# A state-space layer and three later layers: products moved to GpSimd, paired scans, and the later layers as a pipeline of tiles

## What was changed

In layer A GpSimd makes three of the four products with C and VectorE the fourth; they are made in place, in four buffers that hold the scanned states. VectorE makes the diagonals of B. Two states are scanned in one instruction of 1,024 elements: the first decay of the second state is zero, and its carried state enters as two one-column matmuls (a high and a low part in bfloat16) into the PSUM column where it starts. The conversions of weights are issued while the first two chunks run, the input tiles are loaded ahead of them, and the diagonals for the convolution are made after the first layernorm.

Layers B, C and D become one list of stages per tile of 128 rows, without barriers between them: statistics on VectorE by bn_stats, coefficients on GpSimd by a power of -1/2, normalisation on ScalarE, transposes on TensorE, the addition of the residual on GpSimd. Layer B's second half writes both operands of the attention for both sequences into SBUF, the weights of B and D stay in SBUF, and in the attention the scores of the next block of queries are interleaved with the products of this one. The front of layer D's first chunk runs in the last attention.

```diff
@@ order of layer A
     def lagging(self, P):
         if P % 2 == 0 and P >= 2:
             j, dc, p = self.unpair(P - 2)
-            out += [("cmul", j, dc, p // 2), ("carry", j, dc, p // 2)]
+            out += [("carry", j, dc, p // 2), ("cmul" if p // 2 == NQUAD - 1 else "pmul", j, dc, p // 2)]
...
-        out.append(("scan", j, dc, p, 0))
+        out.append(("scan", j, dc, p))
         out += [st for st in lag if st[0] != "gate"]
-        out.append(("scan", j, dc, p, 1))
@@ TensorE, terms of B
         if P >= 2:
-            t.wait_ge(*self.scan.nth(2 * (P - 1)))
-        for tb in range(NSUB):
-            for h in range(2):
-                col = (tb * NST + 2 * p + h) * 128
-                inst = t.do.matmul(self.PS[2 * (P % 2) + h][:, tb * 128:(tb + 1) * 128], self.tile128(self.AWT[g % 2], tb),
-                                   self.ADG[j % 2][:, col:col + 128], start=True, stop=True)
+            t.wait_ge(*self.scan.nth(P - 1))
+        t.wait_ge(*self.inject.ready(j, dc))
+        for h in range(2):
+            bank, n = self.PS[2 * (P % 2) + h], 2 * p + h
+            for tb in range(NSUB):
+                col = (tb * NST + n) * 128
+                inst = t.do.matmul(bank[:, tb * 128:(tb + 1) * 128], self.tile128(self.AWT[g % 2], tb), self.ADG[j % 2][:, col:col + 128],
+                            start=True, stop=tb > 0 or h == 0)
+                if tb == 0 and h:
+                    for part in range(2):
+                        c = part * NST + n
+                        t.do.matmul(bank[:, 0:1], self.IDEN[:], self.AINH[g % 2][:, c:c + 1], start=False, stop=part == 1)
@@ VectorE, the scan
-        v.do.tensor_tensor_scan(out=self.tile512(self.AH[Q % 2], n % 4), data0=self.AA[(2 * P + h) % 8],
-                                data1=self.PS[2 * (P % 2) + h][:], initial=self.HST[:, dc * 16 + n:dc * 16 + n + 1],
+        if Q >= 4 and p % 2 == 0:
+            v.wait_ge(*self.mm.ready("ysum", *self.unquad(Q - 4)))
...
+        v.do.tensor_tensor_scan(out=self.AH[Q % 4][:, p % 2 * 1024:p % 2 * 1024 + 1024], data0=self.AA[P % 4],
+                                data1=self.PSB[P % 2][:], initial=self.HST[:, n:n + 1], op0=ALU.mult,
@@ the product with C
+    def c_product(self, lane, j, dc, k):
+        Q = self.quad(j, dc, k)
+        lane.wait_ge(*self.scan.ready(j, dc, 2 * k + 1))
+        lane.wait_ge(*self.state.ready(j, dc, k))
+        lane.wait_ge(*self.cbd[k].ready(j, k))
+        return lane.do.tensor_tensor(out=self.AH[Q % 4], in0=self.AH[Q % 4], in1=self.ACB[:, k * 2048:(k + 1) * 2048], op=ALU.mult)
@@ conversions of weights
+    def pool_casts(self, stage, j, dc, last=NQUAD - 1):
+        if stage == "ucopy" and j == 0 and dc % 4 == 3:
...
+        if stage == "carry" and last == NQUAD - 1 and j == 0:
+            if dc < 4:
+                self.pool_cast("wout", self.wout_p, self.w_out, dc)
...
@@ layer B, what one turn of the pipeline holds
+        for T in range(n + 4):
+            f = T + 7
...
+            if T < n:
+                out.append(("base", T))
+            if f < n:
+                out += [("fstat", "B", f), ("fmath", "B", f)]
...
+            if 0 <= T - 2 < n:
+                out += [("cstat", T - 2), ("cmath", T - 2)]
+            if 0 <= T - 3 < n:
+                out += [("cdir", T - 3)]
@@ coefficients of a layernorm, on GpSimd
+    def pool_coef(self, kind, k):
...
+        g.do.tensor_tensor(out=st[:, 16:16 + n], in0=st[:, 14:14 + n], in1=self.NHALF[:, 0:n],
+                           op=ALU.pow).then_inc(*self.pool.done("rs", kind, k))
@@ layer D, rows times weights
+    def pe_rows(self, name, T, b, rows, w, by_dve):
+        t, sub = self.T, T % NSUB
...
+        for fc in range(FC):
+            l = self.tile512(rows, fc)[:, sub * 128:(sub + 1) * 128]
+            for half in range(2):
+                inst = t.do.matmul(self.PS[b + half][:], l, w[:, fc * D + half * 512:fc * D + (half + 1) * 512],
+                                   start=fc == 0, stop=fc == FC - 1)
```

More of the change, by code:

```diff
@@ L223, in memory @@
         self.arena_off = 0
[L224 to L227, removed]
+        self.XHT = []
+        self.XFC = []
+        for s in range(NSEQ):
+            self.XHT.append(v(BF16, TS * D))
+            self.XFC.append(v(BF16, FC * SEQ))
+        after_x = self.arena_off
+        self.W0 = v(BF16, FC * D)
+        self.ES = self.W0
@@ L232, in memory @@
+        self.arena_off = f_area
+        self.XR[0], self.XK[0] = v(BF16, FC * 512), v(BF16, FC * 512)
         self.arena_off = 0
[L233 to L240, removed]
@@ L255, in memory @@
-        self.DXI = [v(F32, 1024) for _ in range(8)]
+        self.WK, self.WR, self.WV = (v(BF16, FC * D) for _ in range(3))
+        self.XFD[0] = v(BF16, FC * 544)
+        self.RT = [v(BF16, D) for _ in range(2)]
+        self.DD = [v(BF16, 512) for _ in range(2)]
+        assert self.arena_off <= after_x // 2
+        self.arena_off = after_x // 2
+        self.XFD[1] = v(BF16, FC * 544)
+        self.XR[1], self.XK[1] = v(BF16, FC * 512), v(BF16, FC * 512)
+        self.KACT = [v(BF16, FC * 512) for _ in range(2)]
@@ L257, in signals @@
+        self.KR = [v(BF16, 512) for _ in range(2)]
+        assert self.arena_off <= after_x
     def signals(self):
@@ L266, in signals @@
         self.act = s("act_step", A)
[L267 to L277, removed]
         self.pool = s("pool_step", G)
+        self.inject = s("carry_terms_done", G)
+        self.first = s("first_decay_done", A)
+        self.xin = [s(f"x_tile{i}", dma=True) for i in range(4)]
+        self.xstore = [s(f"x_store{i}", dma=True) for i in range(4)]
         self.axt = [s(f"xhat_transposed{i}", dma=True) for i in range(4)]
@@ L340, in stages_a @@
             out += [("xhat", 0, 2 * hc), ("xhat", 0, 2 * hc + 1), ("tpose", 0, 2 * hc), ("tpose", 0, 2 * hc + 1)]
+        for dc in range(DC):
+            out.append(("cdiag", dc))
         for a in range(0, DC, 2):
@@ new lines, in turn, with front, back, stages_c @@
+    def turn(self, layer, T):
+        return [("fturn", layer, T), ("fcopy", layer, T)]
+    def front(self, layer, T):
+        return [(st, layer, T) for st in ("fload", "fstat", "fmath", "fhat", "fturn", "fcopy")]
+    def back(self, layer, T):
+        return [(st, layer, T) for st in ("rload", "zstat", "zmath", "znorm", "zadd", "zstore")]
+    def stages_c(self):
+        out = [("score", 0, 0, kc) for kc in range(TS)]
+        for s in range(NSEQ):
+            for qb in range(NCH):
+                after = (s, qb + 1) if qb + 1 < NCH else (s + 1, 0)
+                for qs in range(NSUB):
+                    g = qb * NSUB + qs
+                    if qs < NSUB - 1 or after[0] == NSEQ:
+                        out += [("avbank", s, g)] + [("av", s, g, kc) for kc in range(TS)]
+                        out += self.rest_c(s, g)
+                    else:
+                        out.append(("avbank", s, g))
+                        for kc in range(TS):
+                            out += [("av", s, g, kc), ("score",) + after + (kc,)]
+                            if kc == 3:
+                                out += self.rest_c(s, g)
+                    if s == NSEQ - 1 and 4 <= g < 12 and g % 2 == 0:
+                        out += self.front("D", (g - 4) // 2)
+                    if s == NSEQ - 1 and g == 12:
+                        out.append(("edge", 0))
+                    if s == NSEQ - 1 and g >= 12:
+                        out += [("mix", 0, fc) for fc in (2 * (g - 12), 2 * (g - 12) + 1)]
+                    if (s, g) == (0, TS - 1):
+                        out.append(("dweights",))
+        return out + self.rest_c(NSEQ - 1, TS)
@@ new lines, in rest_c, with stages_d @@
+    def rest_c(self, s, g):
+        T = s * TS + g - 1
+        if T < 0:
+            return []
+        return [("rows", T)] + self.back("C", T)
+    def stages_d(self):
+        out = []
+        last = NSUB * NSTEP - 1
+        for i in range(NSTEP):
+            for dcb in range(FC):
+                out += [("k", i, dcb), ("relu", i, dcb), ("kact", i, dcb)]
+                if dcb == 1 and i:
+                    out += self.rest_d(NSUB * i - 1)
+                if i and dcb == 0:
+                    out += self.norm_d(NSUB * (i + 1) + 2)
+                if i and dcb == 2:
+                    out += self.turn_d(NSUB * (i + 1) + 2) + self.norm_d(NSUB * (i + 1) + 3)
+                if i and dcb == 4:
+                    out += self.turn_d(NSUB * (i + 1) + 3) + self.edge_d(i + 1)
+                if i and dcb in (5, 7):
+                    out += self.mix_d(i + 1, (dcb - 5) // 2, (dcb - 3) // 2)
+                if i == 0 and dcb % 2 == 0:
+                    out += self.norm_d(NSUB + dcb // 2)
+                if i == 0 and dcb % 2 == 1:
+                    out += self.turn_d(NSUB + dcb // 2)
+            if i == 0:
+                out += self.edge_d(1)
+            for sub in range(NSUB):
+                T = NSUB * i + sub
```

(149 more changed lines are left out.)

1194 lines of the change are left out of this document (555 added, 639 removed).

## What the kernel has to compute

```python
# layer 1, per sequence (l rows, d channels, n = 16 states)
u, res = split(x @ W_in);  u = silu(causal_conv4(u) + conv_b)
delta_r, B, C = split(u @ W_x);  delta = softplus(delta_r @ W_dt + b_dt)
h[t] = exp(delta[t] * A) * h[t-1] + delta[t] * B[t] * u[t]      # for each (d, n)
y[t] = sum_n h[t] * C[t]
out = ((y + u * D) * silu(res)) @ W_out
# layer 2
out = x @ weight.T + (1/16) * sum_e softmax(x @ gate_w.T)[e] * V[e] @ (U[e] @ x)
# layer 3
out = softmax(cosine(x_i, x_j)) @ x + x
# layer 4 (x_prev is x one row earlier, zero at the start)
r = sigmoid((mu_r*x + (1-mu_r)*x_prev) @ W_r.T);  k = (mu_k*x + (1-mu_k)*x_prev) @ W_k.T
out = r * (relu(k)**2 @ W_v.T)
```

## Where the time went without the edit

| what | us |
|---|---|
| measured, median of 3 runs (lowest to highest) | 6,998.2 (6,948.56 to 6,998.58) |
| the profiled execution | 6,881.07, with a span of 6,879.5 |
| spans of the 8 cores | 6,828.2 to 6,879.5 |
| VectorE busy | 3,922.1 (57%) |
| TensorE busy | 3,459.3 (50%) |
| ScalarE busy | 2,936.2 (43%) |
| GpSimd busy | 1,174.0 (17%) |

### Its profile

The page is one execution under the profiler, slowest core; times in us unless marked ns, Lnnn a source line. Parts: engine busy times, 40 slices in busy tenths (PEclk is TensorE's granted clock), DMA queues, the critical chain, the costliest instruction groups (busy, mean ns, idle before and its releaser), DMA issues.

```text
span 6879.5 us, 71779 instructions; the slowest of 8 cores (6828.2 to 6879.5 us)
## 1 busy us (share of the span) xinstructions
PE 3459.3 (50%) x19912; PEld 1698.0 (25%) x19912; DVE 3922.1 (57%) x4634; ACT 2936.2 (43%) x4444; POOL 1174.0 (17%) x1752
## 2 busy tenths in 40 slices
PE   0367676776767677676662121210943331393322
PEld 0134333333334334343330000100421110141111
DVE  0189998999999899999972122231332223232233
ACT  0268777877877787686651111110211111021111
POOL 0132434233243432424210000000000000000000
PEclk9979898988989888898885565655976665696666
DMA  9612332313223231322212121232122223112222
GB/s 109 149 35 62 91 97 66 109 53 110 71 82 97 64 108 56 102 83 62 67 44 80 49 73 56 60 108 69 59 69 69 67 70 117 58 65 77 67 72 63
DMA packets 493428, 527.50 MB, mean 77 GB/s; under 512 B 252080, under 2 KB 383408, under 8 KB 492400
## 3 DMA queue, kind: packets, MB, share of 16 engines
q1 hardware_dynamic: 354592, 425.15, 20.6%
q0 software_dynamic: 15568, 72.51, 4.7%
q10 hardware_dynamic: 122880, 25.26, 1.8%
HBM read 422.05 MB, written 93.45 MB: 75 GB/s over the span
## 4 chain that ended last, share of the span: by engine, by line
PE 24%; DVE 23%; ACTq 14%; issue 13%; DMA 8%; ACT 8%; POOL 5%; another core or an unknown queue 2%; SPq 2%; DVEq 1%; POOLq 0%
DVE arena L788 12%; PE ps L320 11%; ACTq L1229 5%; ACTq L1258 5%; ACTq L1188 5%; POOL arena L1389 4%; DVE arena L804 4%; PE ps L595 4%; ACT arena L1141 3%; PE ps L576 3%; PE ps L666 2%; DMA wstr<-w0t_p 2%; PE ps L667 2%; DMA arena<-xres_h 1%
## 5 line engine op out<-in xcount | busy, mean ns | idle before, releaser
L788 DVE TENSOR_TENSOR_SCAN arena<-arena,hst,ps 128x512 bf16<-128x512 f16 x2048 | 2478.7, 1263 | 128.4 <-POOL hst L1404 62.7
L1141 ACT ACTIVATE arena<-arena,aneg 128x512 f16<-128x512 bf16 x2048 | 1398.7, 715 | 666.1 <-DVE arena L788 658.6
L576 PE MATMUL ps<-arena 128*128 128x128 bf16 x8192 | 722.1, 239 | 935.2 <-DVE arena L788 916.0
L320 PE MATMUL ps<-arena,wstr 128*128 128x512 bf16 x2560 | 643.7, 399 | 987.8 <-DVE arena L963 698.8
L320 PE MATMUL ps<-arena 128*128 128x512 bf16 x3072 | 750.0, 402 | 665.6 <-DMA arena<-arena 463.1
L576 PEld LDWEIGHTS ps<-arena 128*128 128x128 bf16 x8192 | 587.9, 108 | 1269.3 <-issue 1187.7
L595 PE MATMUL ps<-arena,idenr 128*128 128x512 bf16 x2048 | 711.4, 497 | 2.8 <-DVE arena L804 2.8
L1414 POOL TENSOR_TENSOR arena<-arena 128x2048 bf16<-128x2048 bf16 x128 | 519.4, 4058 | 581.7 <-DVE arena L788 554.3
L320 PEld LDWEIGHTS ps<-arena 128*128 128x128 bf16 x3072 | 307.3, 102 | 1072.2 <-issue 768.7
L320 PEld LDWEIGHTS ps<-arena,wstr 128*128 128x128 bf16 x2560 | 253.0, 103 | 1291.7 <-issue 1071.9
L804 DVE TENSOR_TENSOR arena<-arena 128x2048 bf16<-128x2048 bf16 x385 | 476.5, 1238 | 9.5 <-PE ps L595 9.2
(11 more groups left out here) (141 smaller groups left out, 3502.3 us busy)
## 6 DMA issues: line engine op xcount, KB each, us to landing
arena<-xres_h SPq DMA_DIRECT2D x160, 512.0 KB, 4.4
wstr<-win_p SPq DMA_DIRECT2D x256, 256.0 KB, 3.0
arena<-wout_p SPq DMA_DIRECT2D x128, 512.0 KB, 3.7
xres_h<-arena POOLq DMA_DIRECT2D x96, 512.0 KB, 3.0
arena<-x SPq DMA_DIRECT2D x64, 512.0 KB, 5.9
arena<-cdiag_p SPq DMA_DIRECT2D x128, 256.0 KB, 3.0
arena<-crow SPq DMA_DIRECT2D x32, 512.0 KB, 4.0
wstr<-w0t_p SPq DMA_DIRECT2D x128, 128.0 KB, 2.2
```

The source lines that it names most:

```text
L320: inst = self.T.do.matmul(out, l, r, start=start and i == 0, stop=stop and i == len(pairs) - 1)
L576: inst = t.do.matmul(self.PS[2 * (P % 2) + h][:, tb * 128:(tb + 1) * 128], self.tile128(self.AWT[g % 2], tb), self.ADG[j % 2][:, col:col + ...
L788: v.do.tensor_tensor_scan(out=self.tile512(self.AH[Q % 2], n % 4), data0=self.AA[(2 * P + h) % 8], data1=self.PS[2 * (P % 2) + h][:], init ...
L1141: a.do.activation(out=self.AA[i % 8], in_=self.ADEL[g % 3], func=AF.Exp, bias=0.0, scale=self.ANEG[:, dc * 16 + n:dc * 16 + n + 1]).then_i ...
```

## On the chip

The kernel now needs 32.4% less time.

The new kernel takes 0.676 of the time before, with a 95% interval of 0.664 to 0.687. Its profiled execution took 4,704.2 us with a span of 4,702.6 us, against 6,879.5 us. (The median of its four runs, 4,797 us, lies between runs of 4,704 and 4,719 us and two in which the cores of one die had a lower clock, 4,876 and 4,884 us; the ratio leaves those two out.)

A forecast was written before the change was run, and what follows sets the result against it. The prediction took VectorE to bound the first layer, with TensorE and ScalarE close. The first layer ending near 3,200 us plus 1,320 us for the later layers gave 4,520 us, stated as 4,530 us, range 4,260 to 4,920 us.

The forecast's parts named there:

- the last layer: Layer D, behind the attention: 50 us per chunk, 400 us in all.
- the first layer: Layer A: scans begin near 200 us, 128 units take 2,940 us, a tail 55 us; it ends near 3,200 us.
- the second layer: Layer B as a pipeline, transposes on TensorE and weights resident: 10 us per tile and 60 us of filling, 380 us.
- the attention: Layer C, between the second and the last layer: 270 us for each attention, TensorE already running at 92% and full clock.
- the wait for transposes by DMA: Behind the first layer in the kernel before: TensorE mostly waits, 463 us of it for transposes by DMA.
- The start: Before the first scan: conversions fill the DMA engines for 232 us; postponed, scans begin near 200 us instead of 335 us.
- The unit of the first layer: 16 scans, one block of 128 channels of one chunk: 25.4 us before, about 21.4 us of VectorE after, taken as 23 us.
- its diagonals of B: In each unit of the first layer, VectorE pays about 0.65 us for making diagonals.
- The saving by long scans: In each unit of the first layer, eight long scans instead of sixteen save VectorE perhaps 1 us.
- the stalls: In the first layer VectorE (21.4 us), TensorE (20.8 us) and ScalarE (19.6 us) are close and stall each other: 23 us per unit.
- The way to a slower kernel that was named: In the first layer GpSimd's products stretch to three times their row: 39 us per unit, end near 7,400 us; slower 0.01.
- The later layers: Everything behind the first layer: about 3,280 us before, 1,320 us after as the sum of 380, two times 270 and 400 us.

## Looking back

### Why the prediction was right in its sum, and which terms were off

The prediction put the new kernel at 4,530 us, with a range of 4,260 to 4,920 us, faster with near certainty. The profiled execution took 4,704 us, 174 us above the likeliest case. Direction, order of the terms and the size of the gain held. Against its terms the last layer took 152 us more, the first layer 75 us more and the gap between the first and the second layer 18 us more (73.5 us, as in the kernel before, where 55 us were put); the second layer took 41 us and the attention 15 us less, so a part of the closeness is luck.

**The main cause.** 1,809 of the 2,177 us that the span lost lie behind the first layer, in layers B, C and D (3,226 to 1,416 us), where TensorE's busy time stayed (1,094 and 1,101 us) and its idle time went. Two parts of the change make 1,200 us of that, shown by undoing them: with the old plain order alone the kernel took 629 us more, with the transposes back on DMA alone 713 us more, with both 1,200 us more. They overlap (629 and 713 us make more than 1,200 us), so neither is the cause by itself. In the kernel before, ScalarE's queue issued 768 transposes of 1.27 to 1.29 us each, and 939 us of them stood on the chain that ended last; with both parts undone 938 us stood there again. The other 609 us were not undone by a run; by stretches about half of them lie in layer D. The trace before holds waits of TensorE for streamed weights (108.3, 74.0, 69.5 and 29.5 us, together 281 us) and for gates made one tile at a time (70 us), which are gone in the new kernel (2 us left, for the gates); that those make up the rest is argued and not shown. The prediction put the wait for transposes by DMA at 463 us, which is one of several groups: TensorE's waits for their landing were 1,035 us in all. The figure did not enter its sum.

**The start.** The prediction had scans begin near 200 us once the conversions of weights no longer fill the DMA engines. They began at 197.4 us instead of 340.3 us. Work on the first constants begins at 8.5 us, where it began at 167.5 us with all conversions issued at once; the DMA engines are still busy 76% of the first 100 us. No run undid this part alone, so its cause is read from the two traces.

**The unit of the first layer (one block of 128 channels of one chunk), predicted at 23 us.** It took 23.6 us (3,015 us / 128), against 25.3 us. The prediction added up 21.4 us of VectorE's work and allowed 1.6 us for stalls among three engines that it took to be equally close. The term of VectorE that was off is the price of its diagonals of B: 0.65 us per unit were counted, 1.34 us (171.8 us / 128) were paid, and the weighting, its product of delta and u, rose from 0.42 to 0.61 us. The cause is GpSimd: a small VectorE operation that meets one of its long instructions, a product or the addition of the residual, stands until that has ended. Four diagonals take 0.73 us with GpSimd free and 4.59 us at a product, both ending at 1,676.0 us; with one product instead of three on GpSimd the mean diagonal fell from 405 to 297 ns and the weighting from 608 to 401 ns. The Trainium skill's page "SBUF — State Buffer", section "Who interferes with whom", says that GpSimd and VectorE share a pair of ports, and that a VectorE instruction which needs it and a GpSimd instruction exclude each other, as the first to issue holds it for its whole instruction; the trace agrees for the diagonals and the weighting. The saving by long scans was right (18.3 us per unit, 2,347.4 us / 128, where sixteen short ones took 19.4 us).

The sum came out all the same: VectorE was busy 21.6 us per unit (2,761.7 us / 128). That is luck. The prediction added durations of single groups, 24.2 us per unit for the kernel before, where VectorE was busy only 23.4 us, since the ends of its instructions overlap; this error and the price of the diagonals nearly cancel. The reason given for the stalls did not hold either. TensorE was put at 20.8 us and ScalarE at 19.6 us per unit; they were busy 17.5 us (2,237.7 us / 128) and 17.2 us (2,202.5 us / 128), TensorE in part because a one-column matmul added 0.10 us and not the 0.165 us that were put. VectorE idled 254 us in this layer, 2.0 us per unit, about as long as in the kernel before (241 us). Whether the unit would get shorter with the diagonals back on GpSimd was not measured.

**The move of two products to GpSimd**, the part that the change is named after, is worth 125 us: with them back on VectorE the kernel took 4,827.6 us. 216 us of VectorE's work returned, and 92 us of it went into time in which VectorE had been waiting for others. The way to a slower kernel that was named, GpSimd's products stretched to three times their time, did not come: they take 4.06 us as before.

**The later layers, predicted at 1,320 us**, took 1,416 us. Layer B (380 us predicted, 339 measured) and the attention (540 and 525) were right. Layer D was the miss: 400 us predicted, 552 measured (548 from its first relu), 69 us per chunk instead of 50. The prediction gives no working for the 50 us, but they are just TensorE's busy time (404.8 us / 8 = 50.6 us); its idle time, 147 us, was put at nothing. TensorE waited 107.7 us of it at transposes of tiles that were not yet normalised. Moving those transposes later in its queue won 30 us only (548 to 518 us with layers B to D alone), since TensorE then waited for the relu (61 us) and the mixing (32 us) instead. That layer D hands its tiles through VectorE, GpSimd and ScalarE in a chain which this order does not hide is read from the waits; no run shortened that chain.

### What to carry to other kernels

Read the chain of waits for lines of a queue that issues (ACTq here): an engine that issues many small DMA transposes pays for each in its own order, and a pipeline cannot hide an engine that has become the bound. When work moves from VectorE to GpSimd, price what stays on VectorE again, since short operations can wait for a whole GpSimd instruction, and count only what does not fall into idle time (125 of 216 us here). Add busy time as the profile merges it and not mean durations, which overlap (23.4 against 24.2 us per unit here). For a pipelined layer, a sum of busy time of the busiest engine is a floor: here the layer with many hand-overs took 1.36 times of it (552 / 405 us), the attention with few 1.12 times (525 / 470 us).

### What the runs showed of the hardware that I had not expected

- A VectorE operation of 0.25 us (a 128x128 diagonal in bfloat16) took up to 4.1 us when it met a GpSimd product of 4.06 us, while scans of 2.33 us, with one input in PSUM, were not slowed at all.
- A DMA transpose of one 128x128 block kept ScalarE's queue for 1.27 us (median; 1.28 and 1.34 us on mean in two groups of eight), and ScalarE did no arithmetic meanwhile (20.08 us of idle time, released by "issue", around sixteen of them).
- A matmul of one column lasts 0.169 us on mean but adds only 0.10 us to TensorE's busy time (204.0 us / 2,048), so the sixteen per unit cost 1.6 us and not the 2.6 us that the mean duration suggests.
